# Gated cross-attention and expert layer on one core: batch 0's expert probabilities ahead of silu 1 and glu 1, gate products folded into the attention matmuls

## What was changed

The gate columns of the attended values now come out of the same matmul as the values (`attend` writes 137 columns in place of 129), and the four `attend_gate` products are gone. ScalarE scales them by the inverse sums (`gate_attended`, four small operations among its copies), which VectorE did in one operation in `scores_0`; the transposes of batch 0's first half wait for these, since they reuse a bank. One warming pass of TensorE is replaced by the first `x_gate`. ScalarE does `gap(0)` after silu 0 instead of after silu 1, and VectorE does `probabilities(0)` after glu 0 instead of after glu 1. Batch 1's inverse sums, residuals, statistics and variances each move one step later, and GpSimd's `power(3, ...)` two weight splits later. ScalarE's `hidden_high(0)` comes before `bring(1)` instead of after it.

```diff
--- before.py
+++ after.py
@@ -182,7 +182,7 @@
         ps_e = [[PB[0], H2[0], PB[0], PB[0]], [Y[1]] * T]
         ps_o = [[PB[1], H2[1], H1[0], H1[1]], [Y[1]] * T]
 
-        ps_og, ps_xg = (Y[0][:, k * T * E:(k + 1) * T * E].rearrange("p (i n) -> p i n", n=E) for k in range(2))
+        ps_xg = Y[0][:, 0:T * E].rearrange("p (i n) -> p i n", n=E)
         ps_x2 = [[PB[1], PB[1], PB[0], PB[0]], [Y[1]] * T]
         ps_gate = Y[1]
 
@@ -213,7 +213,7 @@
         s_centre, s_gps, s_g = sem("centre_ready"), sem("gate_psum"), sem("gate_ready")
         s_xgps, s_ec1 = sem("x_gate_psum"), sem("exp_columns_ready1")
         s_stats1, s_var1 = sem("x_stats_ready1"), sem("x_variance_steps1")
-        s_og, s_inv, s_sc0 = sem("gate_attended_psum"), sem("inverse_sums_ready"), sem("scores_ready0")
+        s_res, s_scp, s_inv, s_sc0 = sem("residual_rows_ready0"), sem("gate_attended_scaled"), sem("inverse_sums_ready"), sem("scores_ready0")
 
         s_chain = sem("vector_chain")
         s_var, s_rstd = sem("variance_ready"), sem("rstd_ready")
@@ -337,9 +337,8 @@
             pool.wait_ge(s_gp, 3)
             pool.tensor_tensor(out=gate_pair[:, 1], in0=gate_w, in1=gate_pair[:, 0], op=ALU.subtract).then_inc(s_gp, 1)
             for h in range(3, 14):
-                if h == 12:
-                    power(3, 3, slice(0, T))
                 w_low(h)
+            power(3, 3, slice(0, T))
             for h in range(14, HALVES):
                 low_part(h - 14)
                 w_low(h)
@@ -418,8 +417,16 @@
             exps(0, 2, 3)
             exps(0, 3, 4)
             exp_columns(0, 2, 2, 2)
+            def gate_attended(i):
+                act.wait_ge(s_res, i + 1)
+                act.activation(sc_part[:, i], ps_o[0][i][:, C_VG:DS], ACT.Identity, scale=e_inv[:, 0, i:i + 1]).then_inc(s_scp, 1)
+
+            gate_attended(0)
             x_columns(1, 2, slice(0, TOK))
+            gate_attended(1)
             w_high(2)
+            gate_attended(2)
+            gate_attended(3)
             w_high(3)
             x2_high(0, 0, HALF_COLS[0])
             for h in range(4, 8):
@@ -445,12 +452,14 @@
 
             for s in range(STEPS):
                 silu_step(s)
+                if s == 8:
+                    hidden_high(0)
                 for g in range(HALVES):
                     if bring_step(g) == s:
                         bring(g)
-                if s == 1:
+                if s == 0:
                     gap(0)
-                if s < 9:
+                if s < 8:
                     for j in range(high_done(s - 1) if s else 0, high_done(s) if s else 0):
                         hidden_high(j)
                 for h in range(high_weights_done(s - 1), high_weights_done(s)):
@@ -530,17 +539,20 @@
                 if b == 0:
                     dve.wait_ge(s_inv, i + 1)
                 rows = ps_o[0][i][:, C_VAL:C_VG] if b == 0 else tile_of(ps_o, b, i)
-                note(dve.scalar_tensor_tensor(out=x2[:, b, i], in0=rows, scalar=e_inv[:, b, i:i + 1], in1=x_in[:, b, i],
-                                              op0=ALU.mult, op1=ALU.add))
+                row = dve.scalar_tensor_tensor(out=x2[:, b, i], in0=rows, scalar=e_inv[:, b, i:i + 1], in1=x_in[:, b, i],
+                                               op0=ALU.mult, op1=ALU.add)
+                if b == 0:
+                    row.then_inc(s_res, 1)
+                else:
+                    note(row)
 
             def exp_columns_1():
                 dve.wait_ge(s_et, 4)
                 dve.tensor_copy(e_col[:, 1], ps_e[1][0][0:J]).then_inc(s_ec1, 1)
 
             def scores_0():
-                dve.wait_ge(s_og, 1)
+                dve.wait_ge(s_scp, T)
                 dve.wait_ge(s_xgps, 1)
-                chain(dve.tensor_tensor(sc_part[:], ps_og, e_inv[:, 0].unsqueeze(2).broadcast_to([P, T, E]), ALU.mult))
                 dve.tensor_tensor(sc[:, 0], sc_part[:], ps_xg, ALU.add).then_inc(s_sc0, 1)
 
             def normalise_half(half):
@@ -636,15 +648,16 @@
             for i in range(2):
                 inverse_tile(i)
                 residual_tile(0, i)
-            dve.wait_ge(s_chain, links[0] - 1)
+            dve.wait_ge(s_res, 1)
             part_stats(B, 0, x2[:, 0, 0])
-            dve.wait_ge(s_chain, links[0] - 1)
+            dve.wait_ge(s_res, 2)
             part_stats(B, 1, x2[:, 0, 1])
             variances(B, HALF_TILES[0])
             inverse_tile(2)
             inverse_tile(3)
             residual_tile(0, 2)
             residual_tile(0, 3)
+            dve.wait_ge(s_res, 4)
             all_noted()
             normalise_half(0)
             part_stats(B, 2, x2[:, 0, 2])
@@ -674,19 +687,18 @@
                 glu_step(s)
                 if s == 0:
                     places_as_ones(0)
-                if s == 1:
                     probabilities(0)
-                if s == 2:
+                if s == 3:
                     inverses_1()
-                if s == 3:
+                if s == 4:
                     dve.wait_ge(s_o, 5)
                     for i in range(T):
                         residual_tile(1, i)
-                if s == 4:
+                if s == 5:
                     all_noted()
                     for i in range(T):
                         part_stats(B + 1, i, x2[:, 1, i])
-                if s == 5:
+                if s == 6:
                     variances(B + 1, all_tiles)
                 if s == 13:
                     x2_low(1, 2, slice(0, TOK))
@@ -737,12 +749,9 @@
                 return pe.transpose(tile_of(ps_e, b, i)[0:J], e_row[:, b, i], ident)
 
             def attend(b, i):
-                rows = ps_o[0][i][:, C_SUM:C_VG] if b == 0 else tile_of(ps_o, b, i)
-                return pe.matmul(rows, e_col[:, b, i * P:(i + 1) * P], v_row[:, b, C_SUM if b == 0 else C_VAL:C_VG],
+                rows = ps_o[0][i][:, C_SUM:DS] if b == 0 else tile_of(ps_o, b, i)
+                return pe.matmul(rows, e_col[:, b, i * P:(i + 1) * P], v_row[:, b, C_SUM:DS] if b == 0 else v_row[:, b, C_VAL:C_VG],
                                  start=True, stop=True)
-
-            def attend_gate(b, i):
-                return pe.matmul(ps_og[:, i], e_col[:, b, i * P:(i + 1) * P], v_row[:, b, C_VG:DS], start=True, stop=True)
 
             def x_gate(b, i):
                 return pe.matmul(ps_xg[:, i], x_col[:, b, i * P:(i + 1) * P], gate_c, start=True, stop=True)
@@ -863,17 +872,16 @@
             attend(0, 2).then_inc(s_o, 1)
             attend(0, 3).then_inc(s_o, 1)
             keep_warm(1, PB[0])
-            for i in range(T):
-                last = attend_gate(0, i)
-            last.then_inc(s_og, 1)
             pe.wait_ge(s_xc, 3)
             for i in range(T):
                 last = score(1, i)
             last.then_inc(s_sim, 1)
             keep_warm(1, PB[0])
+            pe.wait_ge(s_scp, T)
             x2_transpose(0, 0)
             x2_transpose(0, 1).then_inc(s_x2t, 1)
-            keep_warm(2, PB[0])
+            keep_warm(1, PB[0])
+            x_gate(0, 0)
 
             first, second = HALF_COLS
             pe.wait_ge(s_wlo, 1)
@@ -895,7 +903,7 @@
             up_part(2, 1, False, x2_lo, first)
             x2_transpose(0, 2)
             x2_transpose(0, 3).then_inc(s_x2t, 1)
-            for i in range(T):
+            for i in range(1, T):
                 last = x_gate(0, i)
             last.then_inc(s_xgps, 1)
             pe.wait_ge(s_xhi, 2)
```

## The program it belongs to

```python
x = x + tanh(g_xattn[0]) * attention(layernorm(x), ctx_1024, Wq, bq, Wk, bk, Wv, bv)
n = layernorm(x)
scores = einsum('btd,ed->bte', n, gate_w)
topk_scores, topk_idx = top_k(scores, 2)
topk_probs = softmax(topk_scores)
total_probs = sum(one_hot(topk_idx, E) * topk_probs[..., None], axis=-2)
h12 = einsum('btd,ehd->bteh', n, w12)
hidden = silu(h12[..., :H]) * h12[..., H:]
expert_out = einsum('bteh,edh->bted', hidden, w3)
y = sum(total_probs[..., None] * expert_out, axis=-2)
out = x + tanh(g_ffn[0]) * y
```

## The kernel as it stood

| | before |
|---|---|
| median of 3 runs | 93.95 us (93.92 to 94.22) |
| the profiled execution | 93.82 us, span 92.0 us |
| TensorE (PE) busy | 87.2 us, 95% of the span |
| VectorE (DVE) busy | 63.5 us, 69% |
| ScalarE (ACT) busy | 64.1 us, 70% |
| GpSimd (POOL) busy | 63.8 us, 69% |
| chain that ended last | PE 85%, DVE 6%, issue 4%, ACT 1% |

### Its profile

One profiled execution on the slowest core, in us unless ns is written; L12 is line 12 of the kernel. 1 busy time (PEld: TensorE's weight loads), 2 busy tenths in 40 slices (PEclk: granted clock), 3 DMA queues, 4 the chain that ended last, 5 costly groups with the idle time before them and its releaser, 6 DMA issues.

```text
span 92.0 us, 1503 instructions
## 1 busy us (share of the span) xinstructions
PE 87.2 (95%) x432; PEld 70.5 (77%) x432; DVE 63.5 (69%) x180; ACT 64.1 (70%) x136; POOL 63.8 (69%) x73
## 2 busy tenths in 40 slices
PE   5999999999999989999999999999999999999960
PEld 4688888997668857786888888888888888888940
DVE  0378888589996995676786946669567998664040
ACT  2587728997898999978729542697996959752210
POOL 6049885996979699999680862089896698995000
PEclk9999999999999999999999999999999999999997
DMA  2949991000049900000000008990000030000012
GB/s 37 316 173 294 422 427 55 4 0 0 7 147 355 388 25 0 0 7 0 0 0 0 5 5 183 349 372 11 0 0 7 0 114 4 0 0 0 0 40 74
DMA packets 3416, 8.80 MB, mean 96 GB/s; under 512 B 720, under 2 KB 1360, under 8 KB 3280
## 3 DMA queue, kind: packets, MB, share of 16 engines
q1 hardware_dynamic: 3120, 8.49, 26.0%
q10 hardware_dynamic: 288, 0.22, 0.8%
HBM read 8.15 MB, written 0.56 MB: 95 GB/s over the span
## 4 chain that ended last, share of the span: by engine, by line
PE 85%; DVE 6%; issue 4%; ACT 1%; DVEq 0%; ACTq 0%
PE H1a L766 12%; PE H2a L766 11%; PE H1b L766 10%; PE H2b L766 9%; PE Ya L795 4%; PE Ya L797 4%; PE Ya L799 4%; PE Yb L797 4%; PE Yb L795 4%; PE Yb L799 4%; PE Ya L727 3%; DVE glu L597 2%; PE PBa L727 1%; PE Yb L733 1%; PE H1a L812 1%
## 5 line engine op out<-in xcount | busy, mean ns | idle before, releaser
L306 POOL TENSOR_TENSOR hid_lo<-hid,hid_hi 128x512 fp32r<-128x512 f32 x31 | 39.5, 1308 | 11.9 <-ACT hid_hi L444 11.8
L444 ACT ACTIVATE hid_hi<-hid 128x512 fp32r<-128x512 f32 x32 | 19.1, 621 | 1.1 <-DVE hid L604 1.1
L300 POOL TENSOR_TENSOR w_lo<-w_raw,w_hi 128x384 fp32r<-128x384 f32 x16 | 15.9, 1014 | 2.2 <-ACT w_hi L361 1.0
L597 DVE TENSOR_TENSOR glu<-silu,H2a 128x512 f32<-128x512 f32 x16 | 11.0, 686 | 9.0 <-ACT silu L438 5.6
L597 DVE TENSOR_TENSOR glu<-silu,H2b 128x512 f32<-128x512 f32 x15 | 10.3, 685 | 4.4 <-ACT silu L438 3.5
L438 ACT ACTIVATE silu<-H1b 128x512 f32<-128x512 f32 x15 | 8.9, 594 | 5.5 <-PE H1b L766 5.4
L438 ACT ACTIVATE silu<-H1a 128x512 f32<-128x512 f32 x16 | 9.5, 593 | 3.3 <-PE H1a L766 3.2
L604 DVE TENSOR_TENSOR hid<-glu,PBa 128x512 f32<-128x512 f32 x16 | 10.9, 681 | 0.7 <-ACT PBa L396 0.7
L604 DVE TENSOR_TENSOR hid<-glu,PBb 128x512 f32<-128x512 f32 x16 | 10.5, 681 | 0.1
L766 PE MATMUL H1a<-x_hi,w_hi 128*128 128x512 f32 (+1 forms) x17 | 7.0, 413 | 0.7 <-DVE glu L597 0.5
L288 POOL TENSOR_TENSOR rstd<-var_eps,minus_half 128x4 f32<-128x4 f32 (+1 forms) x4 | 3.5, 877 | 4.6 <-DVE var_eps L508 4.6
(11 more groups left out here) (219 smaller groups left out, 209.1 us busy)
## 6 DMA issues: line engine op xcount, KB each, us to landing
spread_b<-scratch SPq DMA_DIRECT2D x5, 512.0 KB, 5.2
w_raw<-weights SPq DMA_DIRECT2D x3, 768.0 KB, 6.3
spread_b<-scratch SPq DMA_DIRECT2D x1, 1024.0 KB, 6.8
w_raw<-weights SPq DMA_DIRECT2D x2, 384.0 KB, 4.1
x_in<-x SPq DMA_DIRECT2D x2, 256.0 KB, 3.6
spread_b<-scratch SPq DMA_DIRECT2D x2, 256.0 KB, 3.5
out<-x_n SPq DMA_DIRECT2D x1, 256.0 KB, 2.0
out<-x_n SPq DMA_DIRECT2D x2, 128.0 KB, 1.7
```

Source lines behind the costliest of these rows:

```text
L300: pool.tensor_tensor(out=w_lo[:, h], in0=w_raw[:, h], in1=w_hi[:, h], op=ALU.subtract).then_inc(s_wlo, 1)
L306: pool.tensor_tensor(out=hid_lo[:, s % RING], in0=hid[:, s % SHORT], in1=hid_hi[:, s % RING], op=ALU.subtract).then_inc(s_hlo, 1)
L444: act.activation(hid_hi[:, s % RING], hid[:, s % SHORT], ACT.Copy).then_inc(s_hhi, 1)
L597: dve.tensor_tensor(glu[:, s % RING], silu[:, s % SHORT], H2[bank_of(s)][:], ALU.mult).then_inc(s_glu, 1)
```

## Expected

TensorE was taken to bound the kernel, with time won only where it starts earlier or stops waiting before 34 us. Terms: 0.35 + 0.15 = 0.5 us less, from 93.95 to 93.45 us, range 92.9 to 94.05.

## Timing with the edit

The kernel now needs 0.63% less time.

The changed kernel takes 93.28 us (median of 12 runs, 92.98 to 94.01), the kernel before 93.94 us in the same comparison (12 runs, 93.57 to 94.47). The ratio is 0.9937, 95% interval 0.9911 to 0.9963: by the ratio it is faster by 0.59 us (0.35 to 0.84 us by the interval), by the two medians by 0.66 us. The profiled execution took 93.29 us with a span of 91.5 us.

What follows compares the result with a forecast made beforehand.

Steps and rivals of the forecast that it cites:

- the first term: Front of the kernel: without the gate products, transposes start at about 12.85 instead of 13.20, 0.35 us earlier.
- The start: Transposes and first expert matmul: removing 0.95 us of TensorE products gives 0.35 us, carried to the second half too.
- The probabilities ahead of glu 1: Up to step 7: glu 1 delayed 0.66 us, 0.21 us TensorE wait at 24.34 gone, perhaps 0.4 us gained.
- What is given back: Before glu 7: VectorE fills 0.71 us of idle time and becomes the limit, holding up glu 9.
- the second gain: New order up to step 7: perhaps 0.4 us, of which 0.1 to 0.2 us was kept.
- The strongest way to the other side: Glu 9 pushed back some 0.6 us per collision, transposes gain nothing: 94.4 us; slower by over 0.3%: chance 0.13.

## Afterwards

### Why the prediction was right, and what it had not seen

**Main cause.** The kernel is faster because the four gate products of the attended values left TensorE's queue ahead of the transposes of the normalised rows, and because one of the `x_gate` products moved into a place where TensorE waited. With that part of the change alone the kernel took 93.42 us against 93.88 us (ratio 0.995), and its trace has step 3 and step 12 both 0.56 us earlier, of the 0.63 us of the whole change. With the four products put back on TensorE and all else as changed it took 93.91 us against 93.88 us (ratio 1.0003). The new order of the steps, which the title names first, took 93.81 us against 93.88 us alone (ratio 0.999, no change clear of the noise) and is worth 0.07 us at step 12.

**The sum.** Forecast: 0.35 us from the start and 0.15 us from the new order, 0.5 us less. Measured: 0.59 us less by the ratio. In the traces the two parts are 0.56 and 0.07 us: the first term was too small by 0.21 us and the second too large by 0.08 us, so part of the closeness of the sum is luck.

**The start.** Forecast: without products that cost TensorE 0.95 us the transposes start 0.35 us earlier, and this arrives everywhere. Right: the first expert matmul came 0.39 us earlier counted from the second attention matmul, and with the four products put back on TensorE it stood within 0.01 us of its old place. The four ScalarE operations that replaced VectorE's scaling (0.25 to 0.27 us each) did fit, as forecast; the wait for them ended before the normalised tile was ready. The term that was left out is the moved `x_gate`: the second half of the tokens starts one product sooner, and step 3 was 0.16 us earlier even with the gate products back, while the new order alone left it where it was. That this is the moved product is worked out from these two kernels; it was not moved by itself.

**The probabilities ahead of glu 1.** Forecast: glu 1 is delayed by about 0.66 us, step 4 is just about met, glu 3 comes before the inverse sums and the 0.21 us of waiting before step 5 goes; some 0.4 us in all up to step 7. Right, and a little low: with the new order alone glu 1 came 0.86 us later and step 4 0.06 us later, but step 5 came 0.25 us and step 7 0.55 us earlier. That the probabilities reach the scratch earlier was to be worth nothing: the first copy to PSUM stands directly behind silu 7 in both traces (28.84 after 28.34 before, 27.87 after 27.37 now), without a wait for its transfer.

**What is given back.** Forecast: VectorE fills its 0.71 us of idle time before glu 7 and becomes the limit, and of the second gain only 0.1 to 0.2 us remain. The amount was nearly right (0.07 us), the reason for the most part was not. It was said to be the amount of VectorE's work. In the traces it was mostly one tiny instruction: `var_eps`, on 4 numbers a partition, took 0.68 us where it had taken 0.17 us, and ended within 0.03 us of the end of a GpSimd weight split. Its new place one step later, and GpSimd's power two splits later, had put it beside back-to-back splits instead of in a pause of GpSimd. Behind it glu 7 and the first `hid` were late, ScalarE waited 0.48 us for that `hid`, and everything it did up to silu 10, and so the glu that step 12 waits for, came late by it. With batch 1's means and variances kept in PSUM instead of SBUF, and nothing else altered, `var_eps` took 0.16 us beside a busy GpSimd, step 12 came 0.38 us earlier still (1.06 us ahead at step 8, 1.01 us at step 12), and the kernel took 92.9 us against 94.03 us (ratio 0.9895).

The Trainium skill, page "SBUF — State Buffer", section "Who interferes with whom", says that VectorE and GpSimd share one pair of SBUF ports as an exclusive lock, taken for a whole instruction, and that on VectorE `tensor_scalar` from SBUF to SBUF can take it, when its operands meet certain conditions, as does an instruction with two SBUF inputs while GpSimd reads SBUF. By that rule, the trace agrees: a `tensor_scalar` from SBUF ended with GpSimd's instruction in four kernels (0.65 to 0.70 us), the same one from PSUM did not wait, and a `scalar_tensor_tensor` with both inputs in SBUF took 1.11 us and ended 0.02 us after GpSimd's. One row does not show it: a `tensor_scalar` of 128x128 from SBUF (the second `x_n`) started 0.15 us after GpSimd's power, which reads SBUF and ran for 1.1 us, and took its usual 0.34 us.

**A rival that fell, and a remedy that did not help.** ScalarE's swapped order (`hidden_high` 0 before bring 1) could have given the gain back: with it undone step 12 gained 0.05 us. With GpSimd's power moved back, which gives GpSimd its pause again, `var_eps` was free (0.17 us), but `shift_n`, another VectorE instruction on four numbers, was then held and took 1.11 us, and TensorE waited 0.97 us before step 11; the last step came 0.67 us ahead, against 0.62 us in the changed kernel.

**The strongest way to the other side** was that the reordered ScalarE work would push glu 9 back by some 0.6 us while the transposes gained nothing. Neither happened: glu 9 came 0.98 us earlier, counted from the second attention matmul.

**What stays open.** With batch 1's means and variances in PSUM, TensorE still has gaps before steps 11 and 12 (0.42 and 0.57 us from the start of the last matmul to the next, where 0.24 us is its pace); of the 1.35 us that it is ahead at step 11 (more than the 1.06 us of step 8, since TensorE's old wait there is shorter) 0.34 us are lost by step 12. By that trace it is ScalarE's amount of work that sets step 12 now: ScalarE has no pause from the high part of `hid` 0 to silu 10, and glu 10 waited 0.63 us for that silu. No run tested it. With the gate products back the trace keeps 0.26 us of the gain, and the times, at a ratio of 1.0003 with 0.9976 to 1.003 allowed, nearly none; that difference is not explained.

### What to carry to other kernels

Where one engine is the limit nearly to the end, look for work in its queue that stands ahead of the first instruction whose input is already there: that shift is carried through unchanged. Time won in between lasts only to the next tie with another engine, and a small VectorE instruction between SBUF and SBUF can count there with the time it is held, not with its own (0.68 us in place of 0.17 us here); before it is moved, look at what GpSimd runs at its new place, and whether an operand can lie in PSUM. When gains are tenths of a microsecond, count the steps of two traces from a common instruction behind the input transfers before you compare them.

### What the runs showed of the hardware

- A VectorE addition on 128x4 numbers from SBUF to SBUF took 0.17 us in a pause of GpSimd and 0.65 to 0.70 us while GpSimd ran a subtraction of 128x384 from SBUF (1.0 us), each time ending 0.02 to 0.03 us after the end of GpSimd's instruction. The profile shows no idle time for it: the holding is inside the duration. The same instruction with its input in PSUM took 0.16 us while GpSimd ran.
- The kernel before had it too: `shift_n`, a VectorE instruction on 128x4 numbers with two inputs in SBUF, took 0.46 us there and ended at 32.79, a GpSimd instruction at 32.76; in the changed kernel it took 0.15 us. So part of TensorE's 0.32 us wait at step 11 of the kernel before may have been of this kind, which was not tested by itself.
- Not every VectorE instruction from SBUF to SBUF was held. In the changed kernel the aggregation of the statistics (128x2 from 128x6, four times) ran right before `var_eps` beside the same GpSimd instruction and took 0.15 us each for the last three. The second `x_n`, a `tensor_scalar` of 128x128 from SBUF, started 0.15 us after GpSimd's power on 128x4 numbers and took 0.34 us, as its siblings do when GpSimd is idle. What sets the held ones apart was tested only by the memory of the input.
- Between the first key matmul and the second attention matmul, 4.94 to 5.87 us passed in the eight traces, though the work up to there is the same but for eight columns of an attention matmul (the longest is that of the kernel in which only GpSimd's power was moved back). What that time depends on was not looked into. It is as large as the spread of the runs of one kernel (92.98 to 94.01 us for the changed one).
